# Mixture-of-experts stages: gate weights applied to the experts' outputs, and 26 up projections ahead

### What does this kernel compute?

```python
logits = jnp.einsum('bsd,de->bse', xn, Wr) + br
top_vals, top_idx = jax.lax.top_k(logits, K)          # K = 2
w = jax.nn.softmax(top_vals, axis=-1)
w_full = jnp.einsum('bsk,bske->bse', w, jax.nn.one_hot(top_idx, E, dtype=w.dtype))
y = jnp.zeros(x.shape[:-1] + (DOUT,), x.dtype)
for e in range(E):
    h = jax.nn.gelu(jnp.einsum('bsd,dh->bsh', xn, W1[e]) + b1[e], approximate=False)
    y_e = jnp.einsum('bsh,hd->bsd', h, W2[e]) + b2[e]
    y = y + y_e * w_full[..., e, None]
```

### What does the change do?

The gate weight is now multiplied with an expert's output, not with its hidden units. The output of both groups lies in one 128-partition tile, so one spread serves both: the selector is laid out for that (half as wide, made by `expert_selector`, which writes six blocks of columns in place of three). ScalarE copies the spread weight from PSUM to SBUF (`weight_in`). Each expert's down projection has a PSUM bank of its own (two in turn, `out_e`), VectorE multiplies it by the weight (`weigh`) and adds the product to the output in SBUF (`add_up`). What needs no weight, the biases and the shared blocks, gathers in `plain`, which starts the sum of a chunk (`start_sum`). The ring `g` has 26 buffers in place of 16, so 27 up projections run before the main loop. The diff, without the declarations of the semaphores:

```diff
@@ -46,6 +46,19 @@
         view = out[32 * s:32 * s + 32, :].rearrange("p (c n) -> p c n", n=width)
         pool.affine_select(out=view, in_=view, compare_op=ALU.not_equal, fill=1.0, base=0,
                            pattern=[[-1, 32], [0, width]], channel_multiplier=1).then_inc(selected, 1)
+
+
+def expert_selector(pool, out, E, selected, done):
+
+    if done:
+        pool.wait_ge(selected, done)
+    pool.memset(out[:, :], 0.0).then_inc(selected, 1)
+    pool.wait_ge(selected, done + 1)
+    for s in range(3):
+        for h in range(2):
+            view = out[32 * s:32 * s + 32, :].rearrange("p (e c) -> p e c", c=128)[:, :, 64 * h:64 * h + 64]
+            pool.affine_select(out=view, in_=view, compare_op=ALU.not_equal, fill=1.0, base=-E * h,
+                               pattern=[[-1, E], [0, 64]], channel_multiplier=1).then_inc(selected, 1)
 
 
 def settle(eng, value):
@@ -556,9 +569,9 @@
 CHUNK = COLS // CHUNKS
 GT = 88
 GTILES = COLS // GT
-G_RING = 16
+G_RING = 26
 GATE_EXP = {"L0": 9, "L1": 9, "L2": 3, "L3": 11}
-SELECTED = 4
+SELECTED = 7
 QN, QO = [96, 91], [0, 96]
 QW = QN[0]
 
@@ -1174,11 +1187,14 @@
             ps = lambda name, *shape: ctx.enter_context(nc.psum_tensor(tag + name, [128, *shape], F32))
             sb = lambda name, shape, dt=F32: ctx.enter_context(nc.sbuf_tensor(tag + name, shape, dt))
             hid = [ps(f"hid{k}", 2, PIECE) for k in range(2)]
-            weight, acc = ps("weight", 2, PIECE), ps("acc", 2, PIECE)
-            LG = weight[:, :, :].rearrange("p a n -> p (a n)")
-            TB = weight.bitcast(BF16)
+            out_e = [ps(f"out{k}", PIECE) for k in range(2)]
+            shared_bank = ps("weight_plain", 2, PIECE)
+            weight, plain = shared_bank[:, 0, 0:CHUNK], shared_bank[:, 1, 0:CHUNK]
+            LG = shared_bank[:, :, :].rearrange("p a n -> p (a n)")
+            TB = shared_bank.bitcast(BF16)
             g = [sb(f"g{k}", [128, 2, CHUNK]) for k in range(G_RING)]
-            gw = [sb(f"gw{k}", [128, 2, CHUNK]) for k in range(2)]
+            product = [sb(f"product{k}", [128, CHUNK]) for k in range(2)]
+            weight_in = [sb(f"weight_in{k}", [128, CHUNK]) for k in range(3)]
             val, work, hot1, hot2, w = (sb(n, [GT, R, E]) for n in ("val", "work", "hot1", "hot2", "w"))
             m1, m2, r, ex, rd = (sb(n, [GT, R]) for n in ("m1", "m2", "r", "ex", "rd"))
             parts = sb("parts", [GT, GTILES, 3, 32], BF16)
@@ -1227,35 +1243,37 @@
                         mm.then_inc(hidden_ready, 1)
 
                     def spread(s):
-                        c, e = s // E, s % E
-                        for h in range(2):
-                            if s:
-                                pe.wait_ge(weighed[h], s * per)
-                            pe.matmul(weight[:, h, 0:CHUNK], self.selector[:, 128 * (h * E + e):128 * (h * E + e) + 128],
-                                      parts_T[:, cols(c)], start=True, stop=True).then_inc(spread_ready[h], 1)
+                        if s:
+                            pe.wait_ge(weight_copied, s)
+                        e = s % E
+                        pe.matmul(weight, self.selector[:, 128 * e:128 * e + 128], parts_T[:, cols(s // E)],
+                                  start=True, stop=True).then_inc(spread_ready, 1)
 
                     def down(u):
                         c, e, n = units[u]
-                        if u % NB == 0 and c >= 2:
-                            pe.wait_ge(acc_taken, c - 1)
+                        pe.wait_ge(activated, u + 1)
                         if e is None:
-                            pe.wait_ge(activated, u + 1)
-                            source = g[u % G_RING]
+                            if u % NB == 0 and c:
+                                pe.wait_ge(plain_taken, c)
+                            target, start, stop = plain, u % NB == 0, False
                         else:
-                            pe.wait_ge(weighed[0], turn[u] + 1)
-                            pe.wait_ge(weighed[1], turn[u] + 1)
-                            source = gw[turn[u] % 2]
+                            s, k = turn[u] // per, turn[u] % per
+                            if k == 0 and s >= 2:
+                                pe.wait_ge(weighed, s - 1)
+                            target, start, stop = out_e[s % 2][:, 0:CHUNK], k == 0, k == per - 1
                         for h in range(2):
-                            mm = pe.matmul(acc[rows(h), c % 2, 0:CHUNK], self.w(L + "w2", n * 64, 64), source[:, h, :],
-                                           start=u % NB == 0, stop=False)
+                            mm = pe.matmul(target[rows(h), :], self.w(L + "w2", n * 64, 64), g[u % G_RING][:, h, :],
+                                           start=start, stop=stop)
                         mm.then_inc(multiplied, 1)
 
                     def add_biases(c):
                         if c == 0:
                             pe.wait_ge(b2_step, 4)
+                        elif not shared:
+                            pe.wait_ge(plain_taken, c)
                         for s in range(3):
-                            mm = pe.matmul(acc[:, c % 2, 0:CHUNK], b2_parts[:, s, :], parts_T[:, cols(c)], start=False, stop=s == 2)
-                        mm.then_inc(acc_ready, 1)
+                            mm = pe.matmul(plain, b2_parts[:, s, :], parts_T[:, cols(c)], start=s == 0 and not shared, stop=s == 2)
+                        mm.then_inc(plain_ready, 1)
 
                     for t in range(GTILES):
                         mm = pe.matmul(LG[0:GT, 2 * E * t:2 * E * t + 2 * E], xn[:, GT * t:GT * t + GT], self.w(L + "wr"),
@@ -1273,35 +1291,48 @@
                     pe.wait_ge(copied, 2)
                     pe.wait_ge(self.selected, SELECTED)
                     spread(0)
+                    spread(1)
                     for u in range(len(units)):
                         c, e, n = units[u]
-                        if e is not None and turn[u] % per == per - 1 and u != gated[-1]:
-                            spread(turn[u] // per + 1)
+                        if u % NB == shared:
+                            add_biases(c)
                         down(u)
-                        if u % NB == NB - 1:
-                            add_biases(c)
+                        if e is not None and turn[u] % per == per - 1 and turn[u] // per + 2 < CHUNKS * E:
+                            spread(turn[u] // per + 2)
                         if u + G_RING + 1 < len(units):
                             up(u + G_RING + 1)
 
                 @block.scalar
                 def _(act):
+                    def activate(u):
+                        act.wait_ge(hidden_ready, u + 1)
+                        if u >= G_RING:
+                            act.wait_ge(multiplied, u - G_RING + 1)
+                        act.activation(g[u % G_RING][:, :, :], hid[u % 2][:, :, 0:CHUNK], func,
+                                       bias=self.w(L + "b1", units[u][2], 1)).then_inc(activated, 1)
+
+                    def copy_weight(s):
+                        act.wait_ge(spread_ready, s + 1)
+                        if s >= 3:
+                            act.wait_ge(weighed, s - 2)
+                        act.activation(weight_in[s % 3][:, :], weight, ACT.Copy).then_inc(weight_copied, 1)
+
                     act.wait_ge(self.ffn_loaded[L], 16)
-                    for u in range(len(units)):
+                    for u in range(G_RING):
                         if u == GATE_EXP[L]:
                             act.wait_ge(exped, 1)
                             if softmax_first:
                                 act.activation(work[:, :, :], val[:, :, :], ACT.Exp).then_inc(exped, 1)
                             else:
                                 act.activation(ex[:, :], ex[:, :], ACT.Exp).then_inc(exped, 1)
-                        act.wait_ge(hidden_ready, u + 1)
-                        if u >= G_RING:
-                            user = u - G_RING
-                            if user in turn:
-                                act.wait_ge(weighed[1], turn[user] + 1)
-                            else:
-                                act.wait_ge(multiplied, user + 1)
-                        act.activation(g[u % G_RING][:, :, :], hid[u % 2][:, :, 0:CHUNK], func,
-                                       bias=self.w(L + "b1", units[u][2], 1)).then_inc(activated, 1)
+                        activate(u)
+                    copy_weight(0)
+                    copy_weight(1)
+                    for u in range(len(units)):
+                        if u + G_RING < len(units):
+                            activate(u + G_RING)
+                        if u in turn and turn[u] % per == per - 1 and turn[u] // per + 2 < CHUNKS * E:
+                            copy_weight(turn[u] // per + 2)
 
                 @block.vector
                 def _(dve):
@@ -1311,24 +1342,29 @@
```

(68 more changed lines are left out.)

### What did one profiled run look like?

The page is one execution under the profiler, slowest core; times in us unless marked ns, Lnnn a source line. Parts: engine busy times, 40 slices in busy tenths (PEclk is TensorE's granted clock), DMA queues, the critical chain, the costliest instruction groups (busy, mean ns, idle before and its releaser), DMA issues. The chain is left out here.

```text
span 3171.7 us, 39755 instructions
## 1 busy us (share of the span) xinstructions
PE 2567.7 (81%) x12376; PEld 1014.9 (32%) x12376; DVE 2608.7 (82%) x3429; ACT 1422.1 (45%) x2424; POOL 2040.7 (64%) x1537
## 2 busy tenths in 40 slices
PE   5787878787887878787777887759898978989798
PEld 1222212222222212121211221129726368832622
DVE  5999999999999999999999888967555547745555
ACT  4444445454444444354444453335535335553543
POOL 6999999999999999999989888862101002100100
PEclk7999999999999989999999787879898989999899
DMA  4323232322313232323323133120000042100000
GB/s 133 92 58 95 64 88 60 91 74 73 93 58 94 59 88 62 86 62 88 89 58 88 45 79 87 53 95 1 0 1 1 1 116 71 42 1 1 1 1 10
DMA packets 89777, 186.80 MB, mean 59 GB/s; under 512 B 12992, under 2 KB 42560, under 8 KB 88960
## 3 DMA queue, kind: packets, MB, share of 16 engines
q1 hardware_dynamic: 89600, 184.64, 20.3%
HBM read 152.16 MB, written 32.42 MB: 58 GB/s over the span
## 5 line engine op out<-in xcount | busy, mean ns | idle before, releaser
L527 POOL TENSOR_TENSOR ssm_weighed<-ssm_state,ssm_c_rep 128x750 f32<-128x750 f32 (+2 forms) x960 | 1360.2, 1432 | 148.2 <-DVE ssm_state L469 122.8
L422 ACT ACTIVATE work<-work,a_neg 128x750 f32<-128x750 f32 (+2 forms) x960 | 784.0, 818 | 1013.6 <-PE work L265 1005.7
L265 PE MATMUL work<-ssm_stack,selector 96*128 96x512 bf16 (+3 forms) x2986 | 783.6, 347 | 440.1 <-DVE ssm_state L469 408.3
L469 DVE TENSOR_TENSOR_SCAN ssm_state<-work,ssm_dbx 128x750 f32<-128x750 f32 (+2 forms) x1022 | 1013.3, 1047 | 4.6 <-ACT work L422 4.4
L315 PE MATMUL ysum<-ssm_weighed,ssm_weights 128*64 128x375 f32 (+1 forms) x3584 | 849.9, 555 | 0.7 <-POOL ssm_weighed L527 0.7
L451 DVE TENSOR_TENSOR ssm_dbx<-work,ssm_b_rep 128x750 f32<-128x750 f32 (+2 forms) x640 | 552.1, 863 | 80.3 <-PE work L265 79.0
L265 PEld LDWEIGHTS work<-ssm_stack,selector 96*128 96x128 bf16 x2986 | 188.1, 99 | 1297.8 <-DVE ssm_state L469 829.3
L469 DVE TENSOR_TENSOR_SCAN ssm_state<-work,ssm_pool_dbx 128x187 f32<-128x187 f32 (+2 forms) x514 | 522.6, 1048 | 7.5 <-ACT work L422 6.8
L517 POOL TENSOR_TENSOR ssm_pool_dbx<-ssm_rows_in,ssm_b_rep 128x750 f32<-128x750 f32 (+2 forms) x320 | 458.4, 1433 | 13.5 <-DMA ssm_rows_in<-dx_rows 13.5
L315 PEld LDWEIGHTS ysum<-ssm_weighed,ssm_weights 128*64 128x64 f32 x3584 | 189.5, 144 | 305.3 <-issue 282.4
L1321 DVE TENSOR_TENSOR fL3gw<-fL3weight,fL3g 128x374 f32<-128x374 f32 x128 | 64.0, 542 | 56.4 <-PE fL3weight L1234 56.4
(11 more groups left out here) (467 smaller groups left out, 2966.5 us busy)
## 6 DMA issues: line engine op xcount, KB each, us to landing
ssm_rows_in<-dx_rows SPq DMA_DIRECT2D x512, 187.5 KB, 3.4
split<-ssm_part SPq DMA_DIRECT2D x60, 281.2 KB, 4.1
ssm_stack<-split SPq DMA_DIRECT2D x30, 562.5 KB, 6.9
ssm_rows_in<-dx_rows SPq DMA_DIRECT2D x44, 187.0 KB, 3.3
ssm_rows_in<-dx_rows SPq DMA_DIRECT2D x84, 93.5 KB, 2.7
skewL<-atL2pad SPq DMA_DIRECT2D x16, 282.0 KB, 3.1
dx_rows<-ssm_val SPq DMA_DIRECT2D x12, 375.0 KB, 3.8
atL2sh<-skewL SPq DMA_DIRECT2D x16, 280.5 KB, 3.1
```

The costliest lines, as they stand in the source:

```text
L265: mm = pe.matmul(work[:, start + a:start + b], selector[:, 128 * (k % 16):128 * (k % 16) + 128], stack[gr.i % 2][k // 16][:, 2 * h + t, a: ...
L422: act.activation(work[:, at:at + gr.width], work[:, at:at + gr.width], ACT.Exp, scale=a_neg[:, PAIRS * gr.layer + k:PAIRS * gr.layer + k + ...
L469: op = dve.tensor_tensor_scan(state[u % RING][:, a:a + gr.L], work[:, at + a:at + a + gr.L], source[:, a:a + gr.L], 0.0, ALU.mult, ALU.add)
L527: pool.tensor_tensor(weighed[u % PAST][:, 0:gr.width], state[u % RING][:, 0:gr.width], repeated(c_rep, gr, h), ALU.mult).then_inc(weighed_ ...
```

### How fast was the old version?

| | before |
|---|---|
| measured, median of 3 runs | 3171.47 us (3165.07 to 3175.9) |
| the profiled execution's own time | 3173.48 us |
| its span in the trace | 3171.7 us |
| TensorE matmul busy | 2567.7 us (81%) |
| VectorE busy | 2608.7 us (82%) |
| ScalarE busy | 1422.1 us (45%) |
| GpSimd busy | 2040.7 us (64%) |
| main loop of L0, 2323.0 to 2377.4 us | 54.4 us, TensorE busy 53.5, VectorE 32.4, ScalarE 13.9 |
| main loop of L1, 2474.5 to 2530.5 us | 56.0 us, TensorE busy 55.0, VectorE 32.4, ScalarE 13.9 |
| main loop of L2, 2813.3 to 2934.2 us | 120.9 us, TensorE busy 118.1, VectorE 63.4, ScalarE 49.2 |
| main loop of L3, 3030.9 to 3154.8 us | 123.9 us, TensorE busy 122.4, VectorE 65.8, ScalarE 42.5 |
| TensorE's granted clock, 3031 to 3039 us (start of L3's loop) | 0.59 |
| TensorE's granted clock, 3039 to 3130 us | 1.00 |
| VectorE product of 128x374, PSUM by SBUF | 542 ns |
| ScalarE activation of 128x748 from PSUM (FFN) | 884 ns |
| ScalarE activation of 128x374 from PSUM (norm) | 570 ns |

### What was predicted before the run?

TensorE's time per expert was taken to set the pace of L3's FFN main loop. From 3171.5 us: spreads -33.6, ring +2 and -6, VectorE's pace +5, stage ends +2, first norm -5, giving 3136 us, range 3117 to 3153 us.

### What happened to the run time?

The kernel needs nearly the same time, 0.48% less.

The changed kernel takes 3154.67 us (median of 9 runs, 3152.54 to 3163.17) beside 3171.61 us for the kernel before: a ratio of 0.9952, with a 95% interval of 0.994 to 0.9964. It is 0.5% faster, 17 us, where 36 us had been forecast; the time lies just above the forecast's range, which ended at 3153 us. Its profiled execution has a span of 3152.9 us. Most of what moved lies where the change acts.

| us | L0 | L1 | L2 | L3 | sum |
|---|---|---|---|---|---|
| before | 86.6 | 82.5 | 150.7 | 150.0 | 469.8 |
| changed | 87.5 | 81.8 | 147.1 | 140.3 | 456.7 |
| before: router to first spread | 30.0 | 24.4 | 29.1 | 25.9 | 109.4 |
| changed: router to first spread | 39.8 | 34.2 | 39.2 | 33.6 | 146.8 |
| before: first spread to next norm | 56.6 | 58.1 | 121.6 | 124.1 | 360.4 |

What follows compares the result with a forecast made beforehand.

Steps and rivals of the forecast that it cites:

- 7 us lost: FFN stages: some 5 us for the last 27 experts at VectorE's pace, 2 us for stages ending one VectorE pass later.
- One spread per expert instead of two: FFN main loops: dropping one of two spreads saves 0.21 us per expert, 33.6 us over 160 experts, on TensorE's path.
- two passes per expert: VectorE in the FFN loops: still two passes of about 0.5 us per expert, now product and addition.
- Ten more up projections ahead: Before the FFN loops: L0 and L2 lose 2 us together; L1 and L3 gain 6 us by filling gate waits.
- VectorE's pace: Last 27 experts of L0, L1, L3: 1.0 to 1.1 us instead of TensorE's 0.98 us, some 5 us lost.
- The slow-clock start: L3's FFN start: less of its slow clock, counted within the 6 us gained in L1 and L3.
- The first norm: First norm: a selector half as wide ends its GpSimd fills before VectorE's four products start, 5 us gained.
- The later end of a stage: End of the FFN stages: each ends one VectorE pass later, 2 us lost.
- The way to slower: L0 and L2: ScalarE's copy forces table reloads between Gelu activations, 61 us, ending near 3197 us; slower given 0.04.

### Why the forecast named the right side and missed the size

The forecast was 3136 us, 36 us less; 17 us came. The main cause is the ring of 26: the ten further up projections that it runs ahead of each main loop were forecast to gain 4 us in sum, and cost 9 to 13 us, part of which is a lower clock at the start of the loops. With the ring of 16 put back alone, the changed kernel's four FFN stages took 443.9 us together, against 456.7, 453.5 and 452.7 us in three profiles with 26; the kernel before has 469.8 us. In the kernel before, the ring of 26 alone made the stages 8.0 us longer (477.8 us), and the single spread alone 19.4 us shorter (450.4 us); the two make 11.4 us, beside 13.1, 16.3 and 17.1 us measured for the change. These are sums from one profile of each kernel. The time of the whole scatters too much to show the ring by itself: 0.7% under the kernel before with 16, 0.5 and 0.7% in two groups of runs with 26.

Without its 4 us for the ring, the forecast had the stages 26.6 us shorter (33.6 us saved, 7 us lost); with the ring of 16 they came out 25.9 us shorter. That these lie so close is luck in part, since the other terms miss in both directions.

**One spread per expert instead of two: right in kind, too large.** The forecast took half of the pair's 0.42 us for 160 experts, 33.6 us. The second of a pair costs 0.16 us: with one spread alone in the kernel before, L3's period fell from 2.03 to 1.87 us. That is 25.6 us at most, and alone it made the stages 19.4 us shorter, as behind the last up projection TensorE and VectorE wait for one another. A single spread between the float32 projections takes 0.26 us, so the pair had cost 0.26 and 0.16. The Trainium skill ("TensorE: Matmul & The Clock Gate", section "Wait — 56ns, not 53.3ns?") gives the start-to-start time of back-to-back matmuls at full clock as the columns over 2.4 GHz and about 2.5 ns more; by that, 374 columns are an estimated 158 ns. The trace agrees with 0.16 us for a matmul behind its like; the 0.10 us that the first one takes besides is not in that rule.

**A gain that no term covered.** The forecast let VectorE make two passes per expert before and after. In L2, whose experts have two blocks of hidden units, it made four: 128 products, 61.5 us busy, where product and addition are now 64 passes and 34.7 us. The stretch behind L2's last up projection was 21.2 us, with one spread alone as well, and 16.7 us in the changed kernel with the ring of 16.

**Ten more up projections ahead: wrong.** The forecast had 2 us lost in L0 and L2, 6 us gained in L1 and L3, because there they would fill a wait for the gates. In L1 of the kernel before there was no such wait. VectorE's last step of the gate weights and their transposition on TensorE, before the change and after it:

```profile
2467.93 0.44 DVE L1384 TENSOR_TENSOR fL1parts<-fL1hot,fL1parts 88x272 bf16<-88x272 f32 x1
2470.66 0.96 PE L1270 MATMUL fL1weight<-fL1identb,fL1parts 88*96 88x88 bf16 x17
```

```profile
2462.60 0.44 DVE L1420 TENSOR_TENSOR fL1parts<-fL1hot,fL1parts 88x272 bf16<-88x272 f32 x1
2474.74 0.96 PE L1288 MATMUL fL1weight_plain<-fL1identb,fL1parts 88*96 88x88 bf16 x17
```

The gate weights were finished at 2468.4 us, and the transposition came at 2470.7, behind the last up projection; with ten more, the finished gate weights lay there for 11.7 us. In L3 the wait was 1.6 us. Ten more projections put the loops off by 9.8, 9.7, 9.4 and 8.6 us (L0 to L3) against the ring of 16, and shorten them by 4.4, 6.0, 6.1 and 8.3 us. Two things make the return small. An up projection left out of the loop of L0, L1 or L3 saves 1.87 - 1.13 = 0.74 us, not TensorE's 0.83, since VectorE's product and addition set the pace of an expert without one (the forecast had this pace in a term of its own). And the clock at the start of L0 and L2 fell. In the changed kernel, where a start ran at the same clock with either ring, the ten cost 1.8 us in L0, 1.7 in L1 and 0.4 in L2; most of the rest of the 9 to 13 us goes with the clock.

**VectorE's pace: close, and a wait missed.** The forecast had 1.0 to 1.1 us per expert; it was 1.13 us. With two product buffers, a product waits for the addition issued right before it, and starts 0.67 us after it, where the addition follows the product by 0.46 us. With three buffers the loop ran at TensorE's 1.04 us, and the stretches without up projections were 5.6 us shorter in all.

**The slow-clock start: right for L3, and missed elsewhere.** The forecast expected less of L3's slow start, and had no term for the others. Over 10 us from the transposition of the gate weights on, L3's mean granted clock rose from 0.66 to 0.83 (as a share of 2.4 GHz; the levels are 0.5 and 1); in profiles without a fill it was 0.66 in all three kernels with a ring of 16, and 0.83 in four and 1.00 in one of five with 26. But L0, L1 and L2 went from 1.00, 0.83 and 1.00 to 0.66 each. With spare matmuls in TensorE's two waits ahead of the loop it was 1.00 in all four, and the stages together 11.1 us shorter than in that execution, 7.9 and 7.1 us shorter than in two others. So idle time there takes part in it. But the kernel before with a ring of 26 also had 0.66 in L0, without the second wait, and the changed kernel with three products 1.00 in L1 and L2 without a fill. Why the clock falls in one execution and stage and not in another stays open; that L0 has 1.00 in the three profiles with a ring of 16 and no fill, and 0.66 in the five with 26, points to the longer run-up, but no run here takes that apart.

**The first norm: right.** 5 us were forecast from the smaller selector, whose fills were to end before VectorE's four products start; 6.1 us came (162.2 to 156.1 us from the first norm to the second), and with the old cost put back 162.7 us were there again. The fills ended 1.0 us after the first product's start and held that one alone. Two mechanisms act together: VectorE's products of two SBUF tiles are held while GpSimd's selects run, and the stage ends only when GpSimd has ended: with the old cost back, VectorE was done 4.5 us before the next stage, which began right behind GpSimd's end. The Trainium skill ("SBUF — State Buffer", section "Who interferes with whom") says that a VectorE instruction with two SBUF inputs contends with a GpSimd instruction that reads SBUF, and not with one that only writes it. The trace agrees: a product beside the select took 1.85 us, one beside the memset 0.55 us.

**The later end of a stage: right in kind, too small.** Product and last addition come behind the last down projection, as forecast, but they cost about twice the 2 us: from the start of that projection to the next norm are 3.6 us in place of 2.4 in L0, L1 and L3, and 2.9 in place of 2.4 in L2. Besides, TensorE idles longer there (3.07 us in place of 1.35 behind L0), and the norms behind L0 and L3 ran at 0.83 over their first 10 us, where they had 0.90 and 0.94: from there to the norm ahead of L1's FFN were 61.5 us, and to the end of the kernel 18.1 us, against 60.0 and 16.6 us before.

**The way to slower did not come about.** ScalarE's copy between Gelu activations needed no function table load, and took 0.48 us, less than the 0.57 us reckoned with.

### What carries over to other kernels?

Work brought forward pays as long as the engine that does it would wait in any case; look in the trace for which of two ends last ahead of the loop, and size the ring by that, stage by stage. When a stage's pace is TensorE's, take the worth of one matmul from the start-to-start time of that matmul in its place (here 0.16 us behind its like, 0.26 us between float32 projections), not from a share of a pair. And once a change shifts work to an engine, look for a wait on its own last instruction: a third buffer was worth 0.1 us per expert here.

### What had not been expected of the hardware

A bf16 matmul of 374 columns between float32 matmuls takes 0.26 us from start to start, a further one behind it 0.16 us. A VectorE addition of 128x374 that the next instruction waits for sets that back to 0.67 us after its start, where an instruction that does not wait follows after 0.46 us. And waits of 1.1 and 0.6 us on TensorE ahead of a loop can go with a granted clock of 0.66 over the 10 us that follow, about 3 us in a stage: with them filled, the last up projection of L0 came 10.6 us after the first spread in place of 13.7.
